# Retention stage: one float32 value product by column tiles, row-tiled scores, centring moved into the weights

## The diff under test

The masked scores stay float32 (`am`, now two buffers) and are no longer split. One float32 matmul per head takes 32 columns of the values as stationary operand; four heads write the four 32-row quarters of one 128x128 tile. ScalarE copies the four tiles, and four float32 matmuls against columns of the identity turn them back and pick 16 of each 32 rows. The value weights are multiplied by (identity minus head mean) while they are turned, so the heads come out centred and VectorE's two centring passes are gone. The scores use 64 rows of TensorE (half the array for each head of a pair), so `qT` is one copy of 128 partitions. TensorE's order within a step is new, the state product has moved to another bank, and the last lag is 9.

```diff
-    LAST = 11
+    LAST = 9
+    QUADS, VW, VN = H // 4, 2 * HD, 6
...
# ScalarE
+                    act.activation(inner[:, t % 2], bank[QK].rearrange("p (n t) -> p n t", n=QUADS), ACT.Copy).then_inc(m["inner_copied"], 1)
-                        act.activation(ahi[:, t % 3, h, :], am[:, h, :], ACT.Copy).then_inc(m["ahi_done"], 1)
...
# VectorE
+            dve.wait_ge(blocks_in, 16)
+            dve.scalar_tensor_tensor(out=center[:], in0=blocks[:], scalar=-1.0 / HD, in1=ident[:], op0=ALU.mult, op1=ALU.add).then_inc(centered, 1)
-                    for h in range(2):
-                        rows = slice(h * AW, (h + 1) * AW)
-                        ins = dve.tensor_copy(qT[rows, t % 2, h::2, :], bank16[QA][rows, :].rearrange("p (h t) -> p h t", h=PAIRS))
+                    dve.tensor_copy(qT[:, t % 2], bank16[QA].rearrange("p (h t) -> p h t", h=PAIRS)).then_inc(m["qT_done"], 1)
-                    dve.tensor_tensor(alo[:, t % 3], am[:], ahi[:, t % 3], ALU.subtract).then_inc(m["alo_done"], 1)
-                    dve.tensor_reduce(hsum[:, t % 2], r[:, t % 4], AX.X, ALU.add).then_inc(m["sum_done"], 1)
-                    dve.scalar_tensor_tensor(out=r[:, t % 4], in0=hsum[:, t % 2].unsqueeze(2).to_broadcast([P, H, HD]), scalar=-1.0 / HD,
-                                             in1=r[:, t % 4], op0=ALU.mult, op1=ALU.add).then_inc(m["cen_done"], 1)
...
# TensorE, ahead of the loop
+            pe.wait_ge(centered, 1)
+                    ins = pe.matmul(turned_w, rows, center[:], start=True, stop=True) if n >= 2 * KD else pe.transpose(turned_w, rows, ident[:])
# TensorE, in the loop; its order by lag before: 6, 0, 4, 3, 10, 9; now: 5 (values), 0 (V), 5 (state, output), 0 (Q, K), 3, 8, 4, 7
-                    for h in range(H):
-                        cols = slice(h * HD, (h + 1) * HD)
-                        three(out[:, cols], ahi[:, t % 3, h, :], alo[:, t % 3, h, :], vhi[:, t % 8, cols], vlo[:, t % 8, cols],
-                              t % TS == 0 and h == 0, h == H - 1)
+                    after(pe, "am_done", t, SR)
+                    after(pe, "v_copied", t)
+                    after(pe, "qk_copied", min(s_ - 1, T - 1))
+                    for n in range(QUADS):
+                        for j in range(4):
+                            h = 4 * n + j
+                            ins = pe.matmul(bank[QK][j * VW:(j + 1) * VW, n * P:(n + 1) * P], v[:, t % VN, h * HD:h * HD + VW], am[:, t % 2, h, :],
+                                            start=True, stop=True)
+                    ins.then_inc(m["inner_done"], 1)
...
+                    after(pe, "inner_copied", t)
+                    for n in range(QUADS):
+                        ins = pe.matmul(out[:, n * 4 * HD:(n + 1) * 4 * HD].rearrange("p (j f) -> p j f", f=HD), inner[:, t % 2, n, :], selected,
+                                        start=t % TS == 0 and n == 0, stop=n == QUADS - 1, skip_group_check=True)
...
-                        for p in range(2 * n, 2 * n + 2):
-                            at = (p % 2) * 2 * P
-                            ins = pe.matmul(bank[SC + n % 2][:, at:at + 2 * P], kT[:, t % 2, p, :], qT[:, t % 2, 2 * p:2 * p + 2, :].rearrange("p h t -> p (h t)"),
-                                            start=True, stop=True)
+                        rows = slice(n % 2 * AW, (n % 2 + 1) * AW)
+                        for i in range(4):
+                            p = n // 2 * 4 + i
+                            ins = pe.matmul(sc[:, n % 2, i * P:(i + 1) * P], kT[rows, t % 2, p, :], qT[rows, t % 2, p, :], start=True, stop=True)
```

More of the change, by code:

```diff
@@ L2237, in retention @@
         rot = s.sb("rot", [P, HK, HD])
-        v = s.sb("v", [P, 3, D])
+        v = s.sb("v", [P, VN, D + VW - HD])
         vhi = s.sb("vhi", [P, 8, D], F16)
@@ L2247, in retention @@
         kT = s.sb("kT", [P, 2, PAIRS, P], F16)
-        qT = s.sb("qT", [P, 2, H, P], F16)
+        qT = s.sb("qT", [P, 2, PAIRS, P], F16)
         qdhi = s.sb("qdhi", [P, 4, OCT, P], F16)
         qdlo = s.sb("qdlo", [P, 4, OCT, P], F16)
-        am = s.sb("am", [P, H, P])
-        ahi = s.sb("ahi", [P, 3, H, P], F16)
-        alo = s.sb("alo", [P, 3, H, P], F16)
+        am = s.sb("am", [P, 2, H, P])
+        inner = s.sb("inner", [P, 2, QUADS, P])
+        center = s.sb("center", [P, P])
         st = s.sb("st", [P, OCT, P])
         stx = s.sb("stx", [P, OCT, P])
-        sthi = s.sb("sthi", [P, OCT, P], F16)
-        stlo = s.sb("stlo", [P, OCT, P], F16)
+        sthi = s.sb("sthi", [P, 2, OCT, P], F16)
+        stlo = s.sb("stlo", [P, 2, OCT, P], F16)
         r = s.sb("r", [P, 4, H, HD])
         rsq = s.sb("rsq", [P, 2, H, HD])
-        hsum = s.sb("hsum", [P, 2, H])
         hsq = s.sb("hsq", [P, 2, H])
@@ L2264, in retention @@
         rlo = s.sb("rlo", [P, 2, OCT, P], F16)
-        bank = [s.ps(f"bank{n}", [P, GN])[:] for n in range(8)]
+        bank = [s.ps(f"bank{n}", [P, GN])[:] for n in range(6)]
         bank16 = [b.bitcast(F16) for b in bank]
-        QK, VY, KA, QA, SC, QD, RO = 0, 1, 2, 3, 4, 6, 7
-        w_in, wo_in, c_in = s.sem("w_in"), s.sem("wo_in"), s.sem("c_in")
+        QK, VY, KA, QA, QD, RO = range(6)
+        sc = s.ps("sc", [P, 2, GN])
+        selected = ident[:].rearrange("p (j f) -> p j f", f=VW)[:, :, 0:HD]
+        w_in, wo_in, c_in, blocks_in, centered = (s.sem(n) for n in ("w_in", "wo_in", "c_in", "blocks_in", "centered"))
         consts, w_turned, w_copied, w_ready = (s.sem(n) for n in ("consts", "w_turned", "w_copied", "w_ready"))
@@ L2302, in _ @@
                 sp.dma_start(dst[:], a[name].rearrange("(t p) f -> p t f", p=P)).then_inc(c_in, 16)
-            for dst, name in ((dmask, "c_dmask"), (dq, "c_dq"), (dk, "c_dk"), (dstate, "c_dstate"), (blocks, "c_blocks")):
+            for dst, name in ((dmask, "c_dmask"), (dq, "c_dq"), (dk, "c_dk"), (dstate, "c_dstate")):
                 sp.dma_start(dst[:], a[name]).then_inc(c_in, 16)
@@ L2316, in _ @@
             pool.memset(ka[:, :, :, 3, :], 0.0).then_inc(consts, 1)
-            pool.memset(qT[:], 0.0).then_inc(consts, 1)
-            pool.wait_ge(c_in, 16 * 9)
+            pool.memset(v[:, :, D:], 0.0).then_inc(consts, 1)
+            pool.wait_ge(c_in, 16 * 8)
             for s_ in range(T + LAST + 1):
-                t = parts(s_, 8)
+                t = parts(s_, 6)
                 if t is not None:
@@ L2328, in _ @@
                     pool.tensor_tensor(hvar[:, t % 2], hvar[:, t % 2], mhalf[:, 0:H], ALU.pow).then_inc(m["hrs_done"], 1)
[L2329 to L2335, removed]
                 t = parts(s_, 2)
@@ L2344, in _ @@
                     after(pool, "vhi_done", t)
-                    pool.tensor_tensor(vlo[:, t % 8, :], v[:, t % 3, :], vhi[:, t % 8, :], ALU.subtract).then_inc(m["vlo_done"], 1)
+                    pool.tensor_tensor(vlo[:, t % 8, :], v[:, t % VN, 0:D], vhi[:, t % 8, :], ALU.subtract).then_inc(m["vlo_done"], 1)
+                t = parts(s_, 7)
+                if t is not None:
+                    after(pool, "scaled", t)
+                    part = r[:, t % 4].rearrange("p h f -> p (h f)")
+                    pool.tensor_tensor(part, part, gnp[:, 0, :], ALU.mult).then_inc(m["gam_done"], 1)
+                    after(pool, "gam_done", t)
+                    pool.tensor_tensor(part, part, gnp[:, 1, :], ALU.add).then_inc(m["bet_done"], 1)
                 t = parts(s_, 3)
@@ L2366, in _ @@
             for s_ in range(T + LAST + 1):
-                t = parts(s_, 10)
+                t = parts(s_, 8)
                 if t is not None:
@@ L2397, in _ @@
                     ins.then_inc(m["hi_done"], 1)
+                t = parts(s_, 5)
+                if t is not None:
+                    after(act, "s2", t)
+                    act.activation(sthi[:, t % 2], st[:], ACT.Copy).then_inc(m["sthi_done"], 1)
                 t = parts(s_, 3)
@@ L2401, in _ @@
                     act.activation(kdhi[:, t % 6, :], kd[:, t % 3].rearrange("p h f -> p (h f)"), ACT.Copy).then_inc(m["kdhi_done"], 1)
-                t = parts(s_, 7)
+                t = parts(s_, 5)
                 if t is not None:
-                    after(act, "cen_done", t)
-                    act.activation(rsq[:, t % 2], r[:, t % 4], ACT.Square).then_inc(m["sq_done"], 1)
+                    after(act, "out_done", t)
+                    whole = bank[RO][:, 0:D].rearrange("p (h f) -> p h f", h=H)
+                    if t >= 2:
+                        after(act, "sum2_done", t - 2)
+                    act.activation(rsq[:, t % 2], whole, ACT.Square).then_inc(m["sq_done"], 1)
+                    act.activation(r[:, t % 4], whole, ACT.Copy).then_inc(m["r_copied"], 1)
                 t = parts(s_, 0)
@@ L2412, in _ @@
                     act.activation(qk[:, t % 4], bank[QK].rearrange("p (h f) -> p h f", h=HK), ACT.Copy, scale=1.0 / WS).then_inc(m["qk_copied"], 1)
-                    if t >= 3:
-                        after(act, "vlo_done", t - 3)
```

(120 more changed lines are left out.)

47 lines of the change are left out of this document (9 added, 38 removed).

## The computation

```python
Q, K, V = (jnp.einsum('bsd,hud->bshu', x, W) for W in (WQ, WK, WV))
Q, K = xpos_rotate(Q), xpos_rotate(K)
QK = jnp.einsum('bihd,bjhd->bhij', Q, K)
R = jnp.einsum('bhij,bjhd->bihd', QK * decay_mask(s, scale)[None], V)
# group_norm, per head: (R - mean) * rsqrt(var + eps) * gamma + beta
y = group_norm(R.reshape(b, s, d), gamma, beta, h) @ WO
h = h + y
```

## Baseline

| what | us |
|---|---|
| median of three runs (2752.56 to 2756.48) | 2753.6 |
| the profiled execution, its own time | 2747.78 |
| span of that execution | 2745.9 |
| retention: first projection matmul starts | 1690.05 |
| first masking of scores starts | 1709.65 |
| last masking of scores starts (it takes 2.68) | 1934.98 |
| last addition into X starts (it takes 0.42) | 1985.02 |

### Its profile

One profiled execution on the slowest core, in us unless ns is written; L12 is line 12 of the kernel. 1 busy time (PEld: TensorE's weight loads), 2 busy tenths in 40 slices (PEclk: granted clock), 3 DMA queues, 4 the chain that ended last, 5 costly groups with the idle time before them and its releaser, 6 DMA issues. The chain is left out here.

```text
span 2745.9 us, 40794 instructions
## 1 busy us (share of the span) xinstructions
PE 2150.7 (78%) x15450; PEld 1325.4 (48%) x15450; DVE 1585.1 (58%) x2691; ACT 1326.4 (48%) x2252; POOL 363.4 (13%) x399
## 2 busy tenths in 40 slices
PE   1888878893688888884799944555379999999998
PEld 1666546662212231222688832443246656566665
DVE  3555456557887768735777746877453333333332
ACT  1545445451456734772566723544144444444453
POOL 3000000003000410000221233244400000000000
PEclk9999989997679987996899976876579999999999
DMA  4010101000000000001677831000020000000000
GB/s 120 1 37 1 38 1 37 1 1 22 1 1 1 1 1 1 1 1 34 217 232 236 240 105 48 1 1 1 16 48 32 32 1 31 32 32 1 31 1 31
DMA packets 104729, 114.61 MB, mean 42 GB/s; under 512 B 33448, under 2 KB 81134, under 8 KB 104430
## 3 DMA queue, kind: packets, MB, share of 16 engines
q1 hardware_dynamic: 90480, 89.22, 10.8%
q0 software_dynamic: 5376, 14.69, 2.1%
q10 hardware_dynamic: 8704, 8.39, 0.9%
HBM read 99.69 MB, written 12.58 MB: 41 GB/s over the span
## 5 line engine op out<-in xcount | busy, mean ns | idle before, releaser
L1503 ACT ACTIVATE moe_hf<-moe_pH,moe_b 128x512 f32<-128x512 f32 x256 | 174.1, 680 | 360.4 <-PE moe_pH L1634 360.4
L993 DVE TENSOR_REDUCE attn_qa<-attn_pair 128x1 f16<-128x1024 f32 x256 | 303.8, 1223 | 67.6 <-PE attn_pair L1217 66.7
L896 ACT ACTIVATE attn_arena<-attn_spare 128x512 f32<-128x512 f32 x512 | 269.5, 606 | 95.0 <-PE attn_spare L1244 94.6
L1593 DVE TENSOR_TENSOR moe_hlo<-moe_hf,moe_hhi 128x512 f16<-128x512 f32 x256 | 177.0, 691 | 192.4 <-ACT moe_hhi L1512 191.1
L1652 PE MATMUL moe_pY<-moe_e_lo,moe_hhi 128*128 128x256 f16 x1024 | 279.3, 273 | 0.0
L1653 PE MATMUL moe_pY<-moe_e_hi,moe_hlo 128*128 128x256 f16 x1024 | 279.3, 273 | 0.0
L1650 PE MATMUL moe_pY<-moe_e_hi,moe_hhi 128*128 128x256 f16 x1024 | 279.2, 273 | 0.0
L1632 PE MATMUL moe_pH<-moe_xhi,moe_e_hi 128*128 128x512 f16 x512 | 197.9, 387 | 30.4 <-ACT moe_hf L1503 13.6
L1217 PE MATMUL attn_pair<-attn_kT,attn_qT 64*128 64x512 f16 x512 | 185.8, 455 | 23.6 <-DVE attn_qa L993 12.8
L1580 DVE SCALAR_TENSOR_TENSOR X<-moe_pY,moe_we,X 128x256 f32<-128x256 f32 x128 | 53.1, 477 | 260.6 <-PE moe_pY L1653 260.6
L1633 PE MATMUL moe_pH<-moe_xlo,moe_e_hi 128*128 128x512 f16 x512 | 197.2, 385 | 0.0
(11 more groups left out here) (404 smaller groups left out, 4933.1 us busy)
## 6 DMA issues: line engine op xcount, KB each, us to landing
moe_up_raw<-in_L_ffn_w_gate_proj SPq DMA_DIRECT2D x32, 512.0 KB, 5.2
moe_up_raw<-in_L_ffn_w_up_proj SPq DMA_DIRECT2D x32, 512.0 KB, 7.0
moe_dn_raw<-in_L_ffn_w_down_proj SPq DMA_DIRECT2D x32, 512.0 KB, 3.8
moe_e_raw<-in_L_ffn_W SPq DMA_DIRECT2D x16, 1024.0 KB
trunk_w_raw<-in_L_tok_w SPq DMA_DIRECT2D x10, 1024.0 KB
rows_y<-moe_yo ACTq DMA_DIRECT2D x32, 256.0 KB, 6.3
rows_x<-moe_xn SPq DMA_DIRECT2D x4, 512.0 KB, 3.6
out_h<-X SPq DMA_DIRECT2D x1, 2048.0 KB, 7.5
```

Source lines behind the costliest of these rows:

```text
L896: act.activation(prob[:, n % NP, :], bank[4 + n % NS], ACT.Exp).then_inc(m["exp_done"], 1)
L993: dve.tensor_reduce(qa[:, t, h, MX, 0:1], slot("max", i, u)[:], AX.XY, ALU.max, negate=True).then_inc(m["mx_done"], 1)
L1503: act.activation(hf[:, f % NH, :], pH[:, f % 2, :], ACT.Relu, scale=1.0 / WS, bias=b1[:, bass.ds(i * 2 + e, 1), f]).then_inc(m["hf_done"], 1)
L1593: dve.tensor_tensor(hlo[:, n, f, :], hf[:, f % NH, :], hhi[:, n, f, :], ALU.subtract).then_inc(m["hlo_done"], 1)
```

## Expected

Retention's loop was taken as bound by VectorE's chain, with TensorE a near-equal. 53 us less from first to last masking and 18 less in the drain, against about 3 more for the centring matrix: 68 less, 2685 us, range 2660 to 2715.

## Measured

New time over old: 0.9752, so faster.

| | before | after |
|---|---|---|
| median of four runs, us | 2753.08 | 2684.91 |
| all runs, us | 2751.65 to 2756.48 | 2683.97 to 2687.05 |
| profiled execution, its own time / span, us | 2747.78 / 2745.9 | 2683.97 / 2682.1 |

The ratio is 0.9752, with a 95% interval of 0.9735 to 0.9769: 68.2 us less by the medians. The spans of the two profiled executions differ by only 63.8 us, because retention began 4.3 us later in the second one (1665.76 against 1661.49), behind stages that the change leaves alone. Retention by itself went from 323.5 to 255.5 us, 68.1 less, so the whole difference lies in it. Three marks split it: the first masking of scores, the last one, and the last addition into X. "Steps 5 to 10" is the mean distance from the masking of tile 5 to that of tile 10, the fullest part of the pipeline.

A forecast was written before the change was run, and what follows sets the result against it.

The forecast's parts named there:

- a near-equal: TensorE in retention's loop: busy 43.00 of 70 us, about 10.4 per step, so nearly as limiting as VectorE.
- the state product's new place: TensorE's step: state product behind 16 float32 matmuls and the V projection, making VectorE wait 1 to 1.5 us.
- The wait for the transposed heads: VectorE's 2.91 us idle per full step, for the copy of the transposed heads, should mostly go.
- The removed work: VectorE's step loses 3.8 us: low half of scores (2.28), one 64-partition copy (0.685), two centring passes (0.408, 0.425).
- Full steps of 12.3 us, 53 us from first to last masking: Retention's loop: full steps 12.3 us, lighter 10 to 11; 15 steps go from 225 to 172 us, 53 less.
- The value products themselves: TensorE's float32 value matmuls: 0.1 us each, 1.6 in sum, about what 48 small float16 matmuls cost.
- The drain, 18 us less: After the last masking: 47.8 us becomes 30 through two lags fewer and less waiting, 18 less.
- The prologue: Before the weights are turned: waiting for the centring matrix adds about 3 us.
- The rival: TensorE: four heads' float32 matmuls do not overlap, 10 us per step, about 2793 us; slower given 0.05.

## Review

### Why the prediction was right, and which of its terms were not

The prediction said 2685 us and the kernel took 2684.9, but two large terms missed in opposite directions by about 12 us each. That the sum came out within 0.1 us is luck.

**What bounds the stage.** The prediction called retention bound by VectorE's chain and counted on two things: 3.8 us of work less per step and the end of a 2.9 us wait for the transposed heads. The 68 us are 41 less from the first to the last masking (the masking phase) and 30 less in the drain behind it, with 3 more ahead. The main cause of the 41 is that TensorE and VectorE hand each loop step to and fro, and that TensorE now opens its step with the value products as soon as the masking ends. With one wait added to the changed kernel, so that the value products stand until VectorE has written the low half of the decayed queries, the time goes back from 2684.9 to 2716.7 us, 32 more. By an estimate from TensorE's busy time, up to 11 of the 32 can be its clock: over the masking phase it was granted 0.76 in place of 0.82 and was busy 146.7 us in place of 135.6 for the same 1488 matmul records. But from masking 5 to 10, where that kernel had the higher clock (0.84 against 0.80), its steps were still 1.3 us longer.

Before, TensorE had stood 35.1 us in that same wait. The code has it there, at the head of TensorE's step: the state product went into the bank from which VectorE reads the decayed queries, and the change moves it to another. That the bank was the reason is read from the code; no run took the wait out of the old kernel alone. The prediction's text had TensorE as "a near-equal" and priced the state product's new place as a loss of 1 to 1.5 us of waiting a step, which came true (16.5 us in 14 waits, 1.2 each); it did not name this start as the gain.

**The wait for the transposed heads.** That it would mostly go was right: from the first to the last masking it fell from 26.4 us in nine waits to none. Put back alone in the changed kernel (scores ahead of the transposes again), it returns with 35.4 us and the kernel takes 2699.6 us, 15 more.

**The removed work.** VectorE no longer does 3.8 us of work per step, but from masking 5 to 10 its busy time per step fell by only 1.2 us, from 62.85/5 to 57.00/5, because the instructions that stayed got longer by about 2.5. The other 1.9 us of the 3.1 that a step lost there are less waiting of VectorE (4.0 us a step before, 2.1 after). The stretch before and the stretch after, with length, then busy us and count of TensorE, its weight loads, VectorE, ScalarE and GpSimd, granted clock, DMA share and GB/s:

```profile
1773.55:1856.34 82.79, 48.93 (x518) 34.48 (x518) 62.85 (x120) 39.63 (x90) 35.42 (x41) 0.71 0.00 1
1776.56:1843.96 67.40, 50.91 (x524) 35.58 (x524) 57.00 (x100) 29.37 (x75) 37.29 (x40) 0.80 0.00 1
```

Nor is work removed time gained. With the largest piece alone cut out of the old kernel (2.28 us, 16 times) it took 4 us less, since VectorE then waited for TensorE's state product instead; with a subtraction of that size put back into the changed kernel it took 14 us more. The work became worth something only once the order had uncovered it, and then at most half of 36 us. In the old kernel, moving the scores alone gave 9 to 11 us and cutting this subtraction alone 4. These shares aren't independent and don't sum to the whole: the wait, the early scores and the subtraction, each put back alone, lengthen the masking phase by 33.2, 17.6 and 14.1 us, 65 together, where the change shortened it by 41. The granted clock rose as well, from 0.72 to 0.82 over the masking phase, and no run held it fixed.

**Full steps of 12.3 us, 53 us from first to last masking.** This is the first mis-sized term: 41 us, with steps of 13.48 us from masking 5 to 10 and means of 11.9 us ahead of them and 11.4 behind. The terms that the prediction lists lead from 16.95 to 11.2 to 11.7 us a step, so its 12.3 held 0.6 us or more that no term explains. Two costs were not counted. VectorE's instructions with two inputs from SBUF got longer where GpSimd now runs beside them: the low half of the keys has a mean of 894 ns where it had 468, and TensorE's transposes now wait 24.7 us for it. Instructions that got longer in this way are the 2.5 us a step that VectorE's busy time got back. With GpSimd's three instructions of the step moved beside the masking, full steps took 11.94 us, and VectorE was busy 1.0 us less in each; part of that gain came with a higher granted clock and part went back in later steps at a lower one. And TensorE got four products per tile that turn the values back, 20.4 us in 16 tiles, 1.3 us a step, which the sum left out; how much of it lay on the chain that sets the step no run shows. The value products themselves were priced at 1.6 us a step and took 23.2/16 = 1.45.

**The drain, 18 us less.** This is the second: 30 us less. The prediction took two lags fewer at a modest price and had no term for the sum of squares, which now stands at the head of VectorE's step. In the old drain, the steps after the last masking lasted 11.8, 11.0, 7.7 and 7.6 us, since in each VectorE sat 5.5 to 6.2 us for the transposed heads, behind GpSimd's power (the inverse square root of the variance, 3.05 us) and its two passes over the heads. Now there are two steps fewer, and the first two take 6.3 and 4.8. By the two traces, GpSimd's power started 6.0 us behind the first addition of the drain and now starts 0.6 us behind it, and the next addition follows the start by 5.8 and 5.7 us: the step got shorter by what the sum of squares moved forward. An estimate from these gaps: 15 us for two steps of 7.7 and 7.6 that are gone, 12 for the two that got shorter (22.9 to 11.0), and 3 for the first addition, which now comes 2.7 us behind the start of the last masking in place of 5.6. No run took the two apart, but none of the other moves makes the 30: the old kernel kept a drain of 49.3 us with its subtraction cut out and of 50.1 with its scores moved, and the new one kept 20.0 to 21.3 us with the wait added, the scores moved back, the subtraction put back or GpSimd's order changed.

**The prologue.** Three us more for the centring matrix was right in size: 48.2 to 51.2 us until the first masking, with TensorE standing 2.8 us for that matrix. Turning the weights also took longer, at a granted clock of 0.50 against 0.99, so the wait needn't be the whole of it.

**The rival.** The float32 matmuls of four heads do overlap: 32 records of a mean of 337 ns fill 1.45 us a tile. Run one after another at the 0.622 us of the attention stage's matmuls they would have made the kernel slower by the prediction's own sum, about 2793 us.

### What to carry to other kernels

Where two engines alternate within a step, ask of each piece of work what runs beside it: a subtraction of 2.28 us was worth 4 us in total while the other engine's work covered it, and one wait put back at the start of TensorE's step cost 32. When lags go from a software pipeline, price the drain step by step from the old trace, since steps there have their own waits (7.6 to 11.8 us here, not a share of a full step). And when work moves, look at which engines now run side by side: it can lengthen instructions that the change never touched.

### What the runs showed of the hardware

VectorE's instructions with two tensor inputs in SBUF slow down by a factor of two and more beside GpSimd's tensor instructions (the state update from 0.61 to 1.44 us), and GpSimd's with them (its low half of the decayed keys took 0.85 us in the mean, where 0.66 to 0.68 was usual in the kernel before). From masking 5 to 10, VectorE's groups of the kernel after and then of the one with three GpSimd instructions of the step moved beside the masking:

```profile
L2516 DVE TENSOR_TENSOR ret_rot<-ret_qk,ret_sin 128x256 f32<-128x256 f32 x10 | 6.2, 663 | 0.0
L2490 DVE SCALAR_TENSOR_TENSOR ret_st<-ret_st,ret_dstate,ret_stx 128x128 f32<-128x128 f32 x8 | 4.7, 620 | 0.1
...
L2497 DVE TENSOR_TENSOR ret_r<-ret_r,ret_hvar 128x256 f32<-128x256 f32 x5 | 3.5, 697 | 0.0
```

```profile
L2529 DVE TENSOR_TENSOR ret_am<-ret_sc,ret_dmask 128x512 f32<-128x512 f32 x21 | 13.1, 683 | 1.9 <-PE ret_sc L2655 1.9
...
L2516 DVE TENSOR_TENSOR ret_rot<-ret_qk,ret_sin 128x256 f32<-128x256 f32 x10 | 3.7, 412 | 0.0
...
L2490 DVE SCALAR_TENSOR_TENSOR ret_st<-ret_st,ret_dstate,ret_stx 128x128 f32<-128x128 f32 x8 | 2.5, 349 | 0.1
...
L2497 DVE TENSOR_TENSOR ret_r<-ret_r,ret_hvar 128x256 f32<-128x256 f32 x5 | 2.1, 419 | 0.0
```

The masking, which reads one input from PSUM, takes 683 ns with three GpSimd instructions running beside it and 682 in the kernel after, where these three run elsewhere. The Trainium skill, in "SBUF — State Buffer", section "SBUF: two separate sides", says that VectorE with two SBUF inputs and a GpSimd instruction that reads SBUF take turns on one pair of ports, held for a whole instruction. These traces agree: only instructions with two SBUF inputs grew (412 to 663 ns for the rotation, 419 to 697 for the scaling).

TensorE's last steps got longer with a lower granted clock: in the kernel with those three GpSimd instructions moved, the last five steps from masking to masking took 62.66 us at a granted clock of 0.63, between the levels of 1.2 and 2.4 GHz, against 57.21 us at 0.76 in the kernel after, for the same 464 matmul records and nearly the same VectorE time (44.91 and 45.12 us). TensorE was busy 49.06 us there against 42.71. Before the fall it had run at 0.94 for five steps, where the kernel after had 0.80; no run held the clock fixed.
